# Attention stage of a fused vision block, its two steps written out in another order across five engines

## The chip, the cores and the metric

The program runs on the eight cores of one Trainium2 chip. Each core works on four of the 32 images and none talks to another. The metric is the device time of the slowest core in microseconds. Engines are named as in the profile: PE is TensorE's matmul, PEld its weight load, DVE is VectorE, ACT is ScalarE, POOL is GpSimd, SP issues the DMAs.

## The reference

Only the first of three parts, the attention that makes tokens, is touched, together with the seam to the second part (a state-space scan):

```python
x = features.reshape(b, c, h, s, w, s)                      # s = 4: patches of n = 16 pixels
reduce_feats = x.mean((3, 5)).reshape(b, c, hw).transpose(0, 2, 1)
unf = x.transpose(0, 1, 2, 4, 3, 5).reshape(b, c, hw, n).transpose(0, 2, 3, 1)
q = _ln(reduce_feats, ln_q_w, ln_q_b) @ Wq.T
kv = _ln(unf, ln_kv_w, ln_kv_b) @ Wkv.T                     # 64 channels, 8 heads
attn = jax.nn.softmax(jnp.einsum('bhpd,bhpnd->bhpn', q * scale, k), axis=-1)
aggre = jnp.einsum('bhpn,bhpnd->bhpd', attn, v)
h = reduce_feats + aggre @ proj_w.T + proj_b
...
h = h + scan_block(_layernorm(h))       # forward scan, norm, backward scan, plus conv and gelu
h = h + experts(_layernorm(h))          # 16 experts, each token weighed by its best two
```

## The kernel before

**Tiling.** Channels lie on partitions, two images side by side (2 x 64 = 128). A step is two images, so there are two steps, s = 0 and 1. A step's pixels are 128 x 4096 (16 pixels of each of 256 patches), in four chunks of 1024 columns. On PSUM two slots of two banks carry key chunks, value chunks and spread probabilities in turn; `rows` (two banks) carries sums over channels, four quarters of the patches on four groups of 32 partitions.

**What a step does.** The pixel mean `rf` is summed (DVE L367 to L373 for step 0; POOL L234 to L242 for step 1) and squared on ACT (L274). PE takes mean and mean square (`pre_q`, L579, L580) and projects the query (L583); ACT L284, DVE L411, ACT L289 and L291 make the inverse deviation; DVE multiplies (L416) and adds the bias (L419), which gives q. PE sums the pixels and their squares over channels (L547, `pre_sum`, `pre_sum_squares`), which gives the deviation of each pixel (ACT L297, DVE L424, ACT L301, L303). PE projects key chunks (`project`, L599), DVE multiplies each by q (`weigh_k`, L433) and PE sums these over each head's channels (L547, `sum_d`): the scores. DVE scales them (L498), takes the greatest (L500) and subtracts it (L503), ACT takes the exponential (L328), DVE sums (L513) and inverts (L516), POOL multiplies by the deviation (L250) and by the inverse sum (L253), ACT rounds to 16 bits (L339) and DVE makes the rest beside it (`split_prob`, L442). PE spreads the probabilities to the channels (L599 with `bsel`), DVE multiplies the values in quarters of the patches (`weigh_v`, L450) and adds the sixteen pixels in halves (`halve_v`, L458), PE projects (L644) and DVE adds to `h` (`finish`, L472). ACT moves value chunks from PSUM (L307).

**Order.** It is written out by hand. `schedule` calls `step` for s = 0, 1 and 2; in step s stand the front of step s (keys, values, scores) and the back of step s-1 (probabilities and output). Every engine takes its instructions in the order written, and waits on semaphores. The last call (s = 2) holds the output of step 0, the weighing of step 1's values, and the first part of the scan block ("tower"): norm of step 0's half (PE L790, L796, ACT L1024, L1030, L1032, DVE L1255), projections (L806, L814), `silu` and `softplus` on ACT (L1040, L1057 to L1065), then dt and dx on DVE (L994, L1001, L1005, L1009). dt goes to HBM and comes back spread to rows (DMA `dt_rows`), ACT makes decays of it (L1097), DVE makes inputs (`inject`, L1265, out of PE's L829 and L833) and scans (L1273). There are four runs of scans, then the experts (L895, L896, L904, L1128, L1220, L1382). ACT L1138 rounds the expert weights to 16 bits. On DVE `halve_last` (L465) halves step 1's last two quarters; POOL L259 halves the first two.

## Time and profile before

| | us |
|---|---|
| median of 3 runs (lowest to highest) | 300.04 (299.74 to 301.11) |
| the profiled execution's own time | 302.11 |
| its span, slowest core (core 2) | 300.1 |
| spans of the eight cores | 291.9 to 300.1 |
| busy on the slowest core: PE, DVE, ACT, POOL | 211.2, 216.4, 146.3, 160.6 |

The span is that of one core from its first to its last instruction. The profiled execution took 2.01 us more than its slowest span, and 2.07 us more than the median of the three runs. The attention stage fills about the first 97 us of the span, the scans about 105 to 235 us, and the experts the rest. Shares of busy time over the whole span average over these three.

### The profile page before, as it was taken

The numbers are of one execution on the slowest core, as the hardware profiler recorded it, in microseconds if no ns is written. First come the engines' busy times: TensorE is split into PE (matmuls) and PEld (weight loads), VectorE is DVE, ScalarE is ACT, GpSimd is POOL, SyncE is SP. The second block draws the span as 40 slices with busy tenths as digits, with TensorE's granted clock in tenths as the row PEclk, the third lists the DMA queues.
The fourth block names the chain that finished last, engine by engine and source line by source line (L and its number), as shares of the span: only waits on it lengthen the run. The fifth ranks groups of instructions, "written<-read, shape, count | busy, mean of one in ns | idle before, by whom it ended". The sixth has DMA issues, their size and how long they took to land.

```text
span 300.1 us, 2627 instructions; the slowest of 8 cores (291.9 to 300.1 us)
## 1 busy us (share of the span) xinstructions
PE 211.2 (70%) x800; PEld 73.1 (24%) x804; DVE 216.4 (72%) x231; ACT 146.3 (49%) x218; POOL 160.6 (54%) x100
## 2 busy tenths in 40 slices
PE   0098998895367866557954959477625489999993
PEld 0072242332023511111411233012200023333331
DVE  0737457778986587999998879979999635844442
ACT  3411675322627449795693368743830028333330
POOL 0018006003330036798649943999983736888882
PEclk9999999798576885958795889759855589999998
DMA  7999100000000598599806991389501822466600
GB/s 186 348 293 319 49 0 0 0 1 0 1 2 0 157 224 196 135 180 226 177 35 128 201 238 47 93 185 246 125 0 63 204 87 72 145 192 186 196 5 17
DMA packets 12145, 37.22 MB, mean 124 GB/s; under 512 B 1348, under 2 KB 3684, under 8 KB 11876
## 3 DMA queue, kind: packets, MB, share of 16 engines
q1 hardware_dynamic: 12132, 37.06, 48.0%
q8 instruction: 6, 0.10, 0.1%
q14 instruction: 7, 0.06, 0.1%
HBM read 34.11 MB, written 1.38 MB: 118 GB/s over the span
## 4 chain that ended last, share of the span: by engine, by line
PE 31%; DVE 30%; DMA 13%; issue 11%; ACT 8%; POOL 4%; SPq 1%; POOLq 0%; DVEq 0%; ACTq 0%
DMA arena<-dt_rows 9%; DVE arena L1273 6%; PE psum L904 6%; PE psum L895 5%; DVE psum L1265 5%; PE psum L599 5%; PE psum L896 4%; DMA arena<-in_xin 3%; DVE arena L458 3%; DVE arena L450 2%; DVE arena L419 2%; PE psum L547 2%; POOL arena L1201 1%; PE psum L852 1%; ACT arena L1097 1%
## 5 line engine op out<-in xcount | busy, mean ns | idle before, releaser
L1201 POOL TENSOR_TENSOR arena<-arena 128x1024 f32<-128x1024 f32 (+1 forms) x36 | 75.7, 2116 | 39.5 <-DVE arena L1273 38.1
L1273 DVE TENSOR_TENSOR_SCAN arena<-arena,psum 128x1024 f32<-128x1024 f32 (+1 forms) x36 | 73.3, 2045 | 5.2 <-ACT arena L1097 1.5
L1097 ACT ACTIVATE arena<-arena,neg_a 128x510 f32<-128x510 f32 x64 | 41.8, 709 | 28.7 <-DMA arena<-dt_rows 28.4
L1220 POOL TENSOR_TENSOR arena<-arena 128x512 f32<-128x512 f32 x32 | 40.5, 1269 | 14.8 <-ACT arena L1128 14.8
L1265 DVE TENSOR_TENSOR psum<-psum,arena 128x1024 f32<-128x1024 f32 x32 | 38.8, 1213 | 4.2 <-PE psum L829 2.9
L1128 ACT ACTIVATE arena<-psum 128x512 f32<-128x512 f32 x32 | 19.0, 598 | 39.4 <-PE psum L896 39.3
L1382 DVE TENSOR_TENSOR arena<-psum,arena 128x512 f32<-128x512 f32 x32 | 21.9, 689 | 20.4 <-POOL arena L1220 19.3
L852 PE MATMUL psum<-arena,pack 128*32 128x512 f32 x128 | 28.4, 856 | 10.9 <-POOL arena L1201 10.8
L833 PE MATMUL psum<-arena,rsel 96*128 96x512 bf16 x48 | 18.5, 474 | 17.0 <-DVE arena L1273 14.1
L895 PE MATMUL psum<-arena 128*128 128x512 f16 x64 | 25.5, 398 | 4.7 <-DVE arena L1273 4.7
L896 PE MATMUL psum<-arena 128*128 128x512 f16 x64 | 25.3, 395 | 0.0
L904 PE MATMUL psum<-arena,w 128*64 128x256 f32 x128 | 20.6, 404 | 1.6 <-DVE arena L1382 1.6
L250 POOL TENSOR_TENSOR arena<-arena 128x1024 f32<-128x1024 f32 x2 | 4.7, 2360 | 29.1 <-ACT arena L328 29.1
L599 PE MATMUL psum<-arena,wk_folded 128*128 128x512 f32 x32 | 17.1, 679 | 3.5 <-DVE arena L433 3.5
L829 PE MATMUL psum<-arena,psel 128*128 128x512 bf16 x44 | 14.2, 468 | 7.0 <-POOL arena L1009 4.1
L814 PE MATMUL psum<-arena,pack 128*128 128x512 f32 x24 | 15.5, 752 | 3.9 <-ACT arena L1040 2.6
L599 PE MATMUL psum<-arena,wv_folded 128*128 128x512 f32 x32 | 16.8, 663 | 1.2 <-ACT arena L307 0.7
L307 ACT ACTIVATE arena<-psum 128x1024 f32<-128x1024 f32 x8 | 8.2, 1021 | 17.7 <-PE psum L599 17.7
L234 POOL TENSOR_TENSOR arena<-arena 128x2048 f32<-128x2048 f32 x1 | 4.5, 4523 | 20.6 <-DMA arena<-in_xin 20.6
L450 DVE TENSOR_TENSOR arena<-psum,arena 128x1024 f32<-128x1024 f32 x8 | 9.5, 1211 | 3.8 <-PE psum L599 3.8
L555 PE MATMUL psum<-arena,pack 128*128 128x128 f32 x6 | 1.6, 447 | 15.0 <-DVE arena L380 15.0
L895 PEld LDWEIGHTS psum<-arena 128*128 128x128 f16 x64 | 6.4, 100 | 22.8 <-ACT arena L1128 8.5
(168 smaller groups left out, 325.8 us busy)
## 6 DMA issues: line engine op xcount, KB each, us to landing
arena<-dt_rows SPq DMA_DIRECT2D x32, 512.0 KB, 8.0
arena<-d_rows SPq DMA_DIRECT2D x14, 512.0 KB, 4.0
arena<-in_xin SPq DMA_DIRECT2D x8, 512.0 KB, 10.5
w_raw<-in_wmoe SPq DMA_DIRECT2D x1, 2048.0 KB, 20.4
arena<-arena SPq DMA_DIRECT2D x12, 128.0 KB, 7.1
pack<-in_params SPq DMA_DIRECT2D x1, 1178.0 KB, 15.8
dt_rows<-arena SPq DMA_DIRECT2D x4, 256.0 KB, 2.3
arena<-d_rows SPq DMA_DIRECT2D x4, 256.0 KB, 3.7
```

The source lines that it names most:

```text
L599: mm = pe.matmul(dst[:, b * BANK:(b + 1) * BANK], weights, source[:, b * BANK:(b + 1) * BANK], start=True, stop=True)
L852: mm = pe.matmul(t.y_bank[r % 2][32 * m:32 * m + 32, :], p("ysel", 32 * j, 32), wide(t.state, 4 * quad + m, 1), start=False, stop=(j == 3))
L895: pe.matmul(bank[n % len(bank)], t.w_high[:, at:at + HID], t.tokens[j], start=True, stop=False)
L896: pe.matmul(bank[n % len(bank)], t.w_low[:, at:at + HID], t.tokens[j], start=False, stop=True).then_inc(S(name), 1)
L904: mm = pe.matmul(t.y_bank[j][64 * q:64 * q + 64, 0:T], core.w3[:, 64 * e:64 * e + 64], t.hidden[n % HIDDENS][:, q * T:(q + 1) * T], start= ...
L1097: act.activation(by_seq(wide(t.decay, n, 1))[:, :, 1:T], by_seq(wide(t.landing, n, 1))[:, :, 1:T], ACT.Exp, scale=core.neg_a[:, at:at + 1] ...
L1128: act.activation(t.act_h[n % ACTS], t.h1_bank[n % 2], ACT.Silu).then_inc(S("h1_act"), 1)
L1201: pool.tensor_tensor(part, part, t.cm[r % 2].unsqueeze(1).to_broadcast([128, w, WIDE]), ALU.mult).then_inc(S("ch"), w)
L1220: pool.tensor_tensor(part, part, wide(t.landing, n, 1), ALU.mult).then_inc(S("act_d"), 1)
L1265: dve.tensor_tensor(pair, pair, t.bm[r % 2].unsqueeze(1).to_broadcast([128, 2, WIDE]), ALU.mult).then_inc(S("inject"), 2)
L1273: dve.tensor_tensor_scan(wide(t.state, n, w), wide(t.decay, n, w), wide(t.dx_bank, n, w), 0.0, ALU.mult, ALU.add)\
L1382: dve.tensor_tensor(t.hidden[n % HIDDENS], t.h2_bank[n % 4], t.act_h[n % ACTS], ALU.mult).then_inc(S("hidden"), 1)
```

## The change

It rewrites the schedule of the attention stage; arithmetic and tile sizes stay, but for four things: the query's bias, the number of halvings on GpSimd, where the expert weights are rounded, and a second buffer for the probabilities.

- **SP**: the early parameters (weights of the attention, 483 KB) are issued ahead of the pixels.
- **Query bias**: DVE now scales the query in PSUM (L434), and ACT adds the bias on the way to SBUF (L329). Before, DVE added it from SBUF to SBUF (L419).
- **PE**: key chunks of step 0 start as pixels arrive. `slot_uses` lists what uses the two PSUM slots in which order; the values of step 0 follow its keys, then three key chunks of step 1, then the spreading of step 0's probabilities with the fourth key chunk between, then step 1's values, and step 1's probabilities last.
- **DVE**: step 0's output is complete (halvings, `finish(0)`) ahead of step 1's weighing of values, and dt and dx (L1006 to L1021) stand between the halvings of step 1.
- **POOL** halves five quarters (three of step 0, two of step 1), DVE the other three.
- **ACT** rounds the expert weights in four pieces in the last run of scans (L1155) and takes part in the scan block's first norm ahead of rounding step 1's probabilities.
- `project_xi` "b" and "c" of the first run come ahead of `finish(1)` on PE.

```diff
+            sp.dma_start(core.pack[:, 0:EARLY], params[:, 0:EARLY]).then_inc(S("params_in"), 16)
             load_pixels(0)
-            sp.dma_start(core.pack[:, 0:EARLY], params[:, 0:EARLY]).then_inc(S("params_in"), 16)
...
+    slot_uses = (uses("k", 0, 0, 1, 2, 3) + uses("v", 0, 0, 1, 2, 3) + uses("k", 1, 0, 1, 2) + uses("p", 0, 0, 1) + uses("k", 1, 3)
+                 + uses("p", 0, 2, 3) + uses("v", 1, 0, 1, 2, 3) + uses("p", 1, 0, 1, 2, 3))
+    slot_freed = {"v": "v_out", "k": "kq", "p": "av"}
...
+            mean(1, 1)
+            weigh_prob(0)
+            for c in range(EARLY_HALVES[0]):
+                halve_early(0, c)
+            weigh_prob(1)
+            for c in range(EARLY_HALVES[1]):
+                halve_early(1, c)
             tower_gpsimd(pool, core, t, tower_sem)
...
+            def bias_q(s):
+                act.wait_ge(S("q_scaled"), s + 1)
...
+                act.activation(q, qb[:, 0:T], ACT.Identity, bias=q_bias).then_inc(S("q_out"), 1)
...
-                dve.tensor_tensor(q, qb[:, 0:T], q_rstd, ALU.mult).then_inc(S("q_scaled"), 1)
-                dve.wait_ge(S("q_scaled"), s + 1)
-                dve.wait_ge(S("folded"), 1)
-                dve.tensor_scalar(q, q, q_bias, None, ALU.add).then_inc(S("q_out"), 1)
...
-    act.wait_ge(core.weights_in, 48)
-    act.activation(t.w_high, core.w_raw[:, :], ACT.Copy).then_inc(S("w_split"), 1)
...
+    def high_weights(i, n):
+        cols = slice(i * 2 * EXPERTS * HID // n, (i + 1) * 2 * EXPERTS * HID // n)
+        act.wait_ge(core.weights_in, 48)
+        act.activation(t.w_high[:, cols], core.w_raw[:, cols], ACT.Copy).then_inc(S("w_high"), 1)
```

What the diff doesn't tell by itself is the order on each engine. DVE before, from the last weighing of step 0's values to the first halving of step 1's (L450 weighs values, L458 halves, L442 splits probabilities, L472 adds to `h`, L1255 is the scan block's first norm, L465 halves; dt and dx, L994 to L1009, come after the rest of the halvings and a second L472):

```order
L450 TENSOR_TENSOR arena<-psum,arena 128x16x64
L458 TENSOR_TENSOR arena<-arena 128x2048
L458 TENSOR_TENSOR arena<-arena 128x1024
L458 TENSOR_TENSOR arena<-arena 128x512
L458 TENSOR_TENSOR arena<-arena 128x256
L442 SCALAR_TENSOR_TENSOR arena<-arena,pack 128x1024
L450 TENSOR_TENSOR arena<-psum,arena 128x16x64
L472 TENSOR_TENSOR h<-psum,h 128x256
L450 TENSOR_TENSOR arena<-psum,arena 128x16x64 x3
L1255 SCALAR_TENSOR_TENSOR x_norm<-psum,arena 128x256
L465 TENSOR_TENSOR arena<-arena 128x8x128
```

The same engine now, from the centring of step 1's scores (L498; L473 and L480 halve, L502 sums the exponentials, L487 is `finish(0)`, L457 splits, L465 weighs values, L1006 is dt):

```order
L498 TENSOR_TENSOR arena<-arena 128x1024
L473 TENSOR_TENSOR arena<-arena 128x1024
L473 TENSOR_TENSOR arena<-arena 128x512
L473 TENSOR_TENSOR arena<-arena 128x256
L502 TENSOR_REDUCE arena<-arena 128x64
L487 TENSOR_TENSOR h<-psum,h 128x256
L508 RECIPROCAL arena<-arena 128x64
L1285 SCALAR_TENSOR_TENSOR x_norm<-psum,arena 128x256
L457 SCALAR_TENSOR_TENSOR arena<-arena,pack 128x1024
L465 TENSOR_TENSOR arena<-psum,arena 128x16x64 x4
L480 TENSOR_TENSOR arena<-arena 128x8x128
L1006 TENSOR_TENSOR arena<-arena 128x512
```

Three of step 0's four halvings moved into the exponential of step 1 (the first stands three rows higher), and dt moved from behind all of step 1's halvings to behind the first.

ACT around the exponential of step 0's scores, before (L328 is the exponential, L307 moves values, L279 writes the base of `h`, L270 squares pixels of step 1):

```order
L307 ACTIVATE arena<-psum 128x1024
L279 ACTIVATE h<-arena,cols 128x256
L270 ACTIVATE arena<-arena 128x1024
L307 ACTIVATE arena<-psum 128x1024
L328 ACTIVATE arena<-arena 128x1024
L270 ACTIVATE arena<-arena 128x1024
```

and now (L316 is the exponential, L312 moves values, L279 and L289 belong to the query of step 1):

```order
L312 ACTIVATE arena<-psum 128x1024
L279 ACTIVATE arena<-arena 128x256
L289 ACTIVATE arena<-psum 128x256
L316 ACTIVATE arena<-arena 128x1024
L312 ACTIVATE arena<-psum 128x1024
```

Three value chunks moved from ahead of the exponential to behind it.

PE at the program's start, before (L555 to L558 fold the norm's weights, L579 to L583 are `pre_q`, L599 projects keys, L547 sums pixels):

```order
L555 MATMUL psum<-arena,pack 128x128 x3
L557 MATMUL psum<-pack 128x1
L558 MATMUL psum<-pack 128x1
L579 MATMUL psum<-arena,pack 128x256
L580 MATMUL psum<-arena,pack 128x256
L583 MATMUL psum<-arena,wq_folded 128x256
L563 MATMUL psum<-cols,pack 128x1
L599 MATMUL psum<-arena,wk_folded 128x512 x4
L547 MATMUL psum<-arena,pack 32x512 x8
```

and now (L605 to L609 are `pre_q`, L626 projects, L572 sums):

```order
L580 MATMUL psum<-arena,pack 128x128 x3
L582 MATMUL psum<-pack 128x1
L583 MATMUL psum<-pack 128x1
L626 MATMUL psum<-arena,wk_folded 128x512 x2
L572 MATMUL psum<-arena,pack 32x512 x8
L605 MATMUL psum<-arena,pack 128x256
L606 MATMUL psum<-arena,pack 128x256
L609 MATMUL psum<-arena,wq_folded 128x256
L626 MATMUL psum<-arena,wk_folded 128x512 x2
L572 MATMUL psum<-arena,pack 32x512 x8
```

One key chunk and the pixel sums moved ahead of the query's matmuls.

## Rows read from the trace of the kernel before

**Rows 1.** Spans and mean granted TensorE clock by core.
```profile
core 2: 300.1 us, clock 0.831
die 0 (median of its cores): 295.8 us, clock 0.851
```

**Rows 2.** Stretches of core 2: length, busy us (instructions) per engine, clock, DMA, GB/s.
```profile
72.00:86.00 14.00, 7.53 (x12) 2.39 (x12) 12.70 (x10) 5.47 (x3) 4.09 (x2) 0.51 0.00 1
...
93.00:99.00 6.00, 5.41 (x8) 2.35 (x8) 2.64 (x5) 3.60 (x7) 0.00 (x0) 0.50 0.11 44
...
150.00:175.00 25.00, 15.97 (x57) 3.71 (x54) 22.39 (x16) 14.58 (x24) 18.82 (x12) 0.80 0.63 133
```

**Rows 3.** DMA issues: tensor, queue, count, KB each, us from issue to landing.
```profile
pack<-in_params SPq DMA_DIRECT2D x1, 483.0 KB, 10.6
```

**Rows 4.** Timeline of core 2: start, us, engine, line, operation, idle time before.
```profile
2.60 0.57 SPq L216 DMA_DIRECT2D pack<-in_params  x1
...
10.65 2.55 DVE L367 TENSOR_TENSOR arena<-arena 128x1024 f32<-128x1024 f32 x2 [1.66 <-DMA arena<-in_xin]
...
21.08 4.52 POOL L234 TENSOR_TENSOR arena<-arena 128x2048 f32<-128x2048 f32 x1 [20.64 <-DMA arena<-in_xin]
...
21.50 4.25 DVE L419 TENSOR_SCALAR arena<-arena,cols 128x256 f32<-128x256 f32 x1
...
25.86 2.36 DVE L433 TENSOR_TENSOR arena<-psum,arena 128x1024 f32<-128x1024 f32 x2
...
27.14 1.98 PE L599 MATMUL psum<-arena,wk_folded 128*128 128x512 f32 x4 [1.06 <-DVE arena L433]
...
29.05 1.92 PE L547 MATMUL psum<-arena,pack 128*32 128x512 f32 x16
...
37.36 1.22 DVE L498 TENSOR_TENSOR arena<-psum,arena 128x1024 f32<-128x1024 f32 x1 [2.83 <-PE psum L547]
```

**Rows 5.** Timeline of core 0, the bias of the first query.
```profile
22.23 0.35 DVE L419 TENSOR_SCALAR arena<-arena,cols 128x256 f32<-128x256 f32 x1
```

**Rows 6.** Timeline of core 2, from centring to the second query.
```profile
40.59 1.23 DVE L503 TENSOR_TENSOR arena<-arena 128x1024 f32<-128x1024 f32 x1
...
44.57 1.06 ACT L328 ACTIVATE arena<-arena 128x1024 f32<-128x1024 f32 x1
...
50.06 2.33 DVE L419 TENSOR_SCALAR arena<-arena,cols 128x256 f32<-128x256 f32 x1
```

**Rows 7.** Timeline of core 2, DVE, step 1's scores to the first scans.
```profile
65.68 1.21 DVE L498 TENSOR_TENSOR arena<-psum,arena 128x1024 f32<-128x1024 f32 x1
66.93 1.90 DVE L500 TENSOR_REDUCE arena<-arena 128x64 f32<-128x1024 f32 x1
...
76.65 5.97 DVE L458 TENSOR_TENSOR arena<-arena 128x2048 f32<-128x2048 f32 x4
82.53 1.28 DVE L442 SCALAR_TENSOR_TENSOR arena<-arena,pack 128x1024 f16<-128x1024 f16 x1
84.94 1.22 DVE L450 TENSOR_TENSOR arena<-psum,arena 128x1024 f32<-128x1024 f32 x1 [1.13 <-PE psum L599]
...
95.18 0.42 DVE L472 TENSOR_TENSOR h<-psum,h 128x256 f32<-128x256 f32 x1 [1.32 <-PE psum L644]
96.35 0.69 DVE L994 TENSOR_TENSOR arena<-arena 128x512 f32<-128x512 f32 x1 [0.75 <-ACT arena L1065]
...
105.88 1.23 DVE L1265 TENSOR_TENSOR psum<-psum,arena 128x1024 f32<-128x1024 f32 x1 [1.39 <-PE psum L829]
...
119.20 2.29 DVE L1273 TENSOR_TENSOR_SCAN arena<-arena,psum 128x1024 f32<-128x1024 f32 x1 [1.46 <-ACT arena L1097]
```

**Rows 8.** Timeline of core 2, POOL, second probabilities and early halvings.
```profile
75.68 2.35 POOL L253 TENSOR_TENSOR arena<-arena 128x1024 f32<-128x1024 f32 x1 [1.93 <-DVE arena L516]
...
86.24 1.27 POOL L259 TENSOR_TENSOR arena<-arena 128x512 f32<-128x512 f32 x1 [8.22 <-DVE arena L450]
```

**Rows 9.** Timeline of core 2, ACT, the rounding of the expert weights.
```profile
79.55 3.61 ACT L1138 ACTIVATE arena<-w_raw 128x4096 f16<-128x4096 f32 x1
```

More of the change, by code:

```diff
@@ L168, in attention_and_tower @@
     rstd = [core.take(CH) for _ in range(2)]
-    prob = core.take(CH)
+    prob = [core.take(CH) for _ in range(STEPS)]
     gain = core.take(CH)
@@ L538, in _ @@
+            halve_v(0, 3)
+            sum_exp(1)
+            finish(0)
+            invert_den(1)
+            tower_first(0)
+            split_prob(1)
+            for c in range(KCH):
+                weigh_v(1, c)
+            halve_first(1)
+            tower_first(1)
+            halve_v(1, 1)
+            tower_first(2)
+            halve_v(1, 2)
+            halve_v(1, 3)
+            tower_first(3)
+            finish(1)
             tower_rest()
@@ L1187, in tower_scalar, with first @@
-    for e in range(EXPERTS):
-        silu_hidden(EXPERTS + e)
+    def high_weights(i, n):
+        cols = slice(i * 2 * EXPERTS * HID // n, (i + 1) * 2 * EXPERTS * HID // n)
+        act.wait_ge(core.weights_in, 48)
+        act.activation(t.w_high[:, cols], core.w_raw[:, cols], ACT.Copy).then_inc(S("w_high"), 1)
+    def first(k):
+        if k == 0:
+            square(0)
+        if k == 1:
+            inverse_root(0)
+        if k == 2:
+            act.preload_act_table_set("silu_and_others")
+            silu_xi(0)
+            act.preload_act_table_set("natural_log_exp_and_others")
+        if k == 3:
+            softplus(0)
+            split(0)
+            square(1)
+            inverse_root(1)
@@ new lines, in rest @@
+    def rest():
+        for r in range(4):
+            for k in range(PAIRS):
+                decay(r, k)
+                at = ACT_AT[r]
+                if k == at.get("square"):
+                    square(r + 1)
+                if k == at.get("root"):
+                    inverse_root(r + 1)
+                if k == at.get("silu"):
+                    act.preload_act_table_set("silu_and_others")
+                    if r == 0:
+                        silu_z(0)
+                    silu_xi(r + 1)
+                    silu_z(r + 1)
+                    act.preload_act_table_set("natural_log_exp_and_others")
+                if k == at.get("softplus"):
+                    softplus(r + 1)
+                if k == at.get("parts"):
+                    split(r + 1)
+                if k in at.get("high_weights", ()):
+                    high_weights(k, len(at["high_weights"]))
+            if r == 0:
+                gelu()
+        act.preload_act_table_set("silu_and_others")
+        ratio_tanh(0)
+        tokens_high(0)
+        dispatch_out(0)
+        for e in range(EXPERTS):
+            silu_hidden(e)
+            if e == ACT_LAST["square"]:
+                square(5)
+            if e == ACT_LAST["root"]:
+                act.preload_act_table_set("natural_log_exp_and_others")
+                inverse_root(5)
+                act.preload_act_table_set("silu_and_others")
+            if e == ACT_LAST["tokens"]:
+                tokens_high(1)
+            if e == ACT_LAST["ratio"]:
+                ratio_tanh(1)
+            if e == ACT_LAST["dispatch"]:
+                dispatch_out(1)
+        for e in range(EXPERTS):
+            silu_hidden(EXPERTS + e)
@@ L1191, in tower_gpsimd @@
+    return first, rest
 def tower_gpsimd(pool, core, t, S):
@@ L1386, in add_experts, with first @@
         dve.tensor_tensor(half(h, j), t.y_bank[j][:, 0:T], half(h, j), ALU.add).then_inc(S("y_added"), 1)
[L1388 to L1389 removed]
+    def first(k):
+        if k == 0:
+            scale(0)
+        if k == 1:
+            add_dt(0)
+            times_xi(0)
+        if k == 2:
+            part_rest(0)
+        if k == 3:
+            part_low(0)
     def rest():
[L1392 to L1395 removed]
         scale(1)
```

482 lines of the change are left out of this document (207 added, 275 removed).

## The prediction

> **What bounds the kernel now.** I read three views, in this order. The spans by core first: the slowest core stands 4.3 us over the median of its die and has the lower clock [rows 1], so a part of the metric is the clock that its TensorE gets. Then the busy time by stretches. From 150 to 175 us DVE is busy 22.4 of 25 us [rows 2]: the scans are DVE's, and the change takes nothing from them. What it can win has to be won before the first scan and be carried to the end as a shift. In the attention stage no engine is full: from 72 to 86 us PE is busy 7.5 of 14 us and runs at about half its clock, 0.51 [rows 2]. So the third view is the timeline of that stage, with the eye on who waits for whom. Four waits stand out. (1) The first query is held up: its bias is an addition over 256 columns that takes 4.25 us beside POOL's sum of 4.52 us, and 0.35 us on core 0, where it got in ahead of that sum [rows 4, 5]. The same again at 50.06: 2.33 us [rows 6]. (2) The first exponential begins at 44.57, though the centring ended at 41.82 [rows 6]; ACT was working off value chunks. (3) DVE's split of step 1's probabilities (82.53) stands behind four halvings of step 0 that end there [rows 7]. (4) dt (96.35) stands behind all of step 1's halvings and its output [rows 7].
>
> **The change part by part**, cut at five events that both programs have. Times are those of the profiled execution, core 2, full clock if nothing else is said. A 256-column step takes 0.42 us, as L472 [rows 7], and each hand-over some 0.04.
>
> *Start to the first weighing of keys, now at 25.86* [rows 4]. The parameters landed at 2.60 + 10.6 = 13.2, behind four pixel chunks [rows 3, 4]. Those five transfers are the same in sum, so the last pixel chunk now lands at about 13.2 and the weights early. DVE's first addition waits for the second chunk (about 10.6), the five short copies of the folded weights follow (0.8), then two additions of 1.25 and two short ones (1.1): 16.3, squared on ACT 16.7. PE takes from 12.6 on a key chunk (1.98) and the pixel sums (1.92) [rows 4]: free at 16.5, or at 20.4 if the clock is still half; I take 18.9, since the first matmuls here follow a long idle time. Two mean matmuls (1.0), then six steps of 0.45: 22.6. The bias is now ACT's, out of PSUM, and doesn't meet POOL. Gain 3.3; bounds 1.5 and 4.
>
> *To the scaled scores of step 0, 25.86 to 37.36: 11.5* [rows 4]. Half of this was PE working alone between two pairs of products. Now chunk 1 and the pixel sums are done before. Left are four products and the variance, five times 1.18 (half of L433's 2.36), a wait of 0.3 for chunk 3, the rest of a value chunk on PE (0.4) and the sums over heads (1.92): 8.5. Gain 3.0.
>
> *To the scaled scores of step 1, 37.36 to 65.68: 28.3* [rows 4, 7]. The exponential follows its centring at once (wait 2, 2.75 us) and the second bias of 2.33 goes. In return DVE becomes the bound: from scores to scores it now holds 4.4 (scale, maximum, centring), 3.3 (sum, inverse, query), then ten operations of 1.15 (four products, four weighings, split, variance) and 1.0 of late folding, together 20.2, and idles some 4.9 until step 1's first key chunk, which stands on PE behind step 0's last value chunk. So 25.1, gain 3.2; bounds 1.5 (one group of matmuls at half clock) and 4.5.
>
> *To the first weighing of step 1's values, 65.68 to 84.94: 19.3* [rows 7]. Scale, a quarter's halving, maximum, centring: 1.2 + 0.7 + 1.9 + 1.2 = 5.1. Exponential 1.1, POOL's product 2.4; meanwhile DVE does one halving and then waits for POOL, because two SBUF operands and a POOL instruction don't go together: L458's four took 5.97 where 2.2 + 1.2 + 0.7 + 0.4 are their own, and the 1.4 more is the time to the end of L253 at 78.03 [rows 7, 8]. After it 0.7 + 0.4, the sum of exponentials 1.9, output 0.4, inverse 0.55: 12.7. POOL again 2.35, rounding 1.1, split 1.28 [rows 7], spreading 0.5: 18. Ahead of the rounding ACT now has the scan block's norm, which hangs on a value chunk, a centring and a variance on PE. At half clock these three are 3 us longer, and PE has just stood still behind DVE. The stretch from 72 to 86 is the nearest row and it is at half clock [rows 2], so I take 20.5: **a loss of 1.2**; bounds +1.5 and -2.
>
> *To dt, 84.94 to 97.04 (96.35 + 0.69): 12.1* [rows 7]. Four weighings, one halving, dt: 4 x 1.15 + 1.25 + 0.7 = 6.6 if ACT has `softplus` ready, which it has by half a microsecond. At half clock spreading takes 1.2 us a quarter beside the projections between, and the weighings come every 2.5 us: 8.2. I take 7.9, gain 4.2; bounds 3.9 and 5.5.
>
> *To the first `inject`, 97.04 to 105.88: 8.8* [rows 7]. It gets longer. Behind dt still stand the halvings, output, norm of the second half, and PE's four projections of it ahead of dx's spreading: 3.5 + 1.1 + 3.2 + 1.8 + 1.4 = 11.0, and 13.5 at half clock. Before, this chain ran beside dt and dx; now it is the last to end. I take 12.8, a loss of 4.0; bounds -2.2 and -4.7.
>
> Sum to there: 3.3 + 3.0 + 3.2 - 1.2 + 4.2 - 4.0 = 8.5. Then the scan at 119.20 waited 1.46 for a decay [rows 7], that is for dt's way through HBM. dt now leaves some 11 us ahead of the first `inject` instead of 8.8, so that wait goes: **8.5 + 1.4 = 9.9**.
>
> *What costs nothing.* Rounding the expert weights (3.61 [rows 9]) lay in ACT's idle time and goes in four pieces into the last run of scans. ACT is busy 14.6 of 25 us in the scans [rows 2]; should its decays come late there, 2 us at most. Five quarters are halved on POOL: 1.27 each [rows 8], against 0.6 on DVE (half of one of the halvings of 1.2). POOL had been idle 8.22 us before the first [rows 8], and the last one ends before DVE needs it. A page of the Trainium skill speaks against this part: GPSIMD Engine Reference, section Engine selection, holds VectorE about twice as fast for two-input elementwise work and sends such work there. The rows agree on the speed. By that rule five quarters cost 3.2 us more, and the time would be 293.3; by the rows they run where POOL is idle, and it stays 290.1.
>
> **The time.** The profiled execution, 302.1, would be 292.2. It lies 2.07 over the median, 300.04, from which the same 9.9 gives **290.1 us**. Core 0 didn't meet wait 1 and gains some 3.9 less, but its span is 292.8, so it doesn't become the slowest.
>
> **Rivals.**
> *The clock holds.* PE stays at full clock through the sparse stretch. Then the three middle values go to their good ends: 2.5 + 1.3 + 1.8 = 5.6 more, 284.5. For it: the dense order of keys and values before. Against: PE waits for DVE over the whole second exponential. 12%.
> *The second chain eats more.* A group or two of step 1's matmuls fall to half clock (1.7 each), and the last four terms come at their bad ends (0.8 + 0.3 + 0.7): 3.5 to 5 less, 293.6 to 295.1. For it: PE's pauses while DVE weighs. 13%.
> *Slower than before.* PE falls to half clock already in step 1's dense stretch, because it waits there for slots that DVE and ACT free one at a time. Between step 0's and step 1's scores and behind them stand eleven groups of 1.7 us (four keys, four values, three sums), each then 1.7 longer. DVE's 4.9 us of idle time hide two or three; the others lie on the path, 8 x 1.7 = 14: 304. It decides from six groups on. For it: 0.51 with 7.5 of 14 us busy [rows 2]. Against: eleven groups in some 27 us make PE busier than that. 5%. The Trainium skill, TensorE: Matmul & The Clock Gate, section HAM oscillation, tells of kernels in which pauses between bursts throttle every burst; the row of 72 to 86 agrees that it happens here.
> *It doesn't do what it says.* If the parameters landed no earlier than 10.6, nothing would change, as DVE waits for the second chunk anyway; if they still landed at 13.2, folding would end at 15.5 and the forecast be 1.5 us worse. That lies inside the range.
>
> **Chances.** Forecast (287.5 to 293.5) 70%, the two cases beside it 12% and 13%, slower 5%. The range from 284 to 296 takes in all bounds but the last case. A measurement of this kernel tells about 0.5%, 1.5 us, from no change. Faster by more than that 0.93, within it 0.02, slower 0.05.
>
> **What would show it.** In the profile after: first weighing of keys near 22.6 on all cores, with no long operation beside POOL's first sum; scaled scores near 31 and 56.5; the exponential within 0.1 us of its centring; a halving on DVE that waits for POOL; the weighing of step 1's values from about 77; dt at 85 with PE's clock near 0.5 around it; the first `inject` at 97.4, released by PE; no wait of the fifth scan for a decay; from there on the same distances. I am wrong if step 1's scores come later than 60, or if the scans' own stretch grows, through ACT's four pieces or otherwise.

## The result, and the profile after

| | before | after |
|---|---|---|
| median of 4 runs, us (lowest to highest) | 299.89 (299.37 to 301.11) | 290.21 (289.7 to 291.75) |
| ratio, 95% interval | | 0.969 (0.9665 to 0.9716) |
| the profiled execution's own time | 302.11 | 291.75 |
| its slowest core, span | core 2, 300.1 | core 4, 289.7 |
| mean of the eight spans | 295.1 | 286.2 |

The forecast was 290.1. The spans and clocks of the profiled execution after, by core (answers to [rows 1]):

```profile
core 0: 287.3 us, clock 0.851
...
core 4: 289.7 us, clock 0.835
...
core 6: 282.1 us, clock 0.867
```

The timeline of core 4 after from the start to the scaled scores of step 0 (answers to [rows 4]; columns as there):

```profile
5.31 0.29 DVE L396 TENSOR_SCALAR arena<-pack 128x128 f32<-128x128 f32 x1 [5.31 <-DMA pack<-in_params]
...
12.74 3.76 PE L626 MATMUL psum<-arena,wk_folded 128*128 128x512 f32 x4 [4.40 <-DVE cols L407]
...
16.43 1.93 PE L572 MATMUL psum<-arena,pack 128*32 128x512 f32 x16
...
21.22 0.43 DVE L434 TENSOR_TENSOR psum<-psum,arena 128x256 f32<-128x256 f32 x1 [0.93 <-ACT arena L296]
...
21.69 0.47 ACT L329 ACTIVATE arena<-psum,cols 128x256 f32<-128x256 f32 x1 [0.50 <-DVE psum L434]
...
22.27 2.35 DVE L448 TENSOR_TENSOR arena<-psum,arena 128x1024 f32<-128x1024 f32 x2 [0.61 <-ACT arena L329]
...
23.04 4.56 POOL L237 TENSOR_TENSOR arena<-arena 128x2048 f32<-128x2048 f32 x1 [22.59 <-DMA arena<-in_xin]
```

The parameters are there at 5.3 instead of 13.2, and PE starts at 12.7 at half its later pace (four products in 3.76 us where L626 takes 1.88 from 19.69 on; the clock column reads 1.00 there and does not show it). The bias takes ACT 0.47 us (L329). On core 4 POOL's sum begins only behind it; on cores 0, 1, 2, 6 and 7 the sum is already under way, and L329 takes 0.47 or 0.48 us all the same. The second part, DVE of core 4 from step 1's scores to the first scans (answers to [rows 7]):

```profile
30.95 1.22 DVE L492 TENSOR_TENSOR arena<-psum,arena 128x1024 f32<-128x1024 f32 x1 [2.38 <-PE psum L572]
...
43.22 1.23 DVE L448 TENSOR_TENSOR arena<-psum,arena 128x1024 f32<-128x1024 f32 x1 [3.87 <-PE psum L626]
...
56.19 1.23 DVE L492 TENSOR_TENSOR arena<-psum,arena 128x1024 f32<-128x1024 f32 x1 [0.33 <-PE psum L572]
...
61.01 4.42 DVE L473 TENSOR_TENSOR arena<-arena 128x1024 f32<-128x1024 f32 x3
...
73.11 0.42 DVE L1285 SCALAR_TENSOR_TENSOR x_norm<-psum,arena 128x256 f32<-128x256 f32 x1 [5.08 <-ACT arena L1044]
...
76.48 3.58 DVE L465 TENSOR_TENSOR arena<-psum,arena 128x1024 f32<-128x1024 f32 x3 [1.13 <-PE psum L626]
...
83.78 0.68 DVE L1006 TENSOR_TENSOR arena<-arena 128x512 f32<-128x512 f32 x1
...
97.88 1.23 DVE L1295 TENSOR_TENSOR psum<-psum,arena 128x1024 f32<-128x1024 f32 x1 [1.75 <-PE psum L840]
...
109.87 2.29 DVE L1303 TENSOR_TENSOR_SCAN arena<-arena,psum 128x1024 f32<-128x1024 f32 x1
```

Scaled scores stand at 30.95 and 56.19, the first weighing of step 1's values at 76.48, dt ends at 84.46, the first `inject` begins at 97.88. The fourth scan, which waited 1.46 us for a decay before, begins at 109.87 without a wait. (The prediction calls it the fifth; the row at 119.20 is the fourth.) Between them, POOL's last product for step 1's probabilities and their rounding on ACT, core 4:

```profile
68.17 2.34 POOL L253 TENSOR_TENSOR arena<-arena 128x1024 f32<-128x1024 f32 x1 [3.02 <-DVE arena L508]
```

```profile
72.99 1.04 ACT L322 ACTIVATE arena<-arena 128x1024 f16<-128x1024 f32 x1
```

How PE stood beside it, in stretches of core 4 after (answers to [rows 2]: length, busy us of PE, PEld, DVE, ACT and POOL, clock, DMA):

```profile
16.00:60.00 44.00, 41.42 (x180) 16.19 (x180) 30.93 (x38) 22.17 (x32) 17.50 (x9) 1.00 0.40 125
64.00:70.00 6.00, 4.51 (x7) 2.24 (x8) 4.03 (x4) 0.00 (x0) 2.98 (x2) 0.51 0.00 0
70.00:75.00 5.00, 3.02 (x9) 1.23 (x7) 1.36 (x2) 4.00 (x6) 0.52 (x1) 0.84 0.02 5
75.00:80.00 5.00, 4.13 (x8) 1.39 (x9) 3.87 (x4) 2.30 (x3) 2.22 (x2) 0.50 0.00 0
80.00:88.00 8.00, 3.06 (x7) 1.09 (x5) 6.57 (x10) 4.78 (x8) 0.33 (x2) 0.92 0.09 33
88.00:94.00 6.00, 4.96 (x10) 2.85 (x10) 1.41 (x3) 1.61 (x4) 0.00 (x0) 0.50 0.85 187
```

From 16 to 60 PE is 94% busy and never below full clock; from 60 to 90 the granted clock changes five times between its two levels.

For the experiments it helps to have one table. It gives, for the profiled run of each kernel, the mean over the eight cores of the start of an event, read from the timelines (us), and beside it the medians of all runs:

| kernel | first key weighing | scores 0 | scores 1 | first inject | fourth scan | median | ratio to before, 95% |
|---|---|---|---|---|---|---|---|
| before | 25.2 | 37.2 | 64.4 | 103.4 | 118.0 | 299.89 | |
| after | 22.0 | 30.7 | 56.0 | 96.5 | 108.5 | 290.21 | 0.969 (0.9665 to 0.9716) |
| e1_bias_dve | 25.5 | 35.6 | 60.8 | 101.2 | 113.2 | 294.56 | 0.9857 (0.9815 to 0.9899) |
| e2_before_bias_act | 22.3 | 35.8 | 60.6 | 99.0 | 113.8 | 295.53 | 0.9854 (0.9825 to 0.9883) |
| e10_sum_waits | 22.3 | 31.1 | 56.4 | 96.5 | 108.5 | 288.87 | 0.9651 (0.9612 to 0.969) |
| e3_params_late | 27.3 | 36.0 | 61.2 | 101.0 | 113.0 | 293.88 | 0.9823 (0.9792 to 0.9853) |
| e11_before_two | 23.9 | 37.4 | 62.3 | 100.6 | 115.2 | 295.43 | 0.987 (0.9836 to 0.9904) |
| e4_halves_dve | 22.8 | 31.5 | 56.7 | 99.4 | 111.4 | 290.77 | 0.972 (0.9691 to 0.975) |
| e8_dt_late | 22.2 | 30.9 | 56.1 | 97.2 | 109.5 | 290.54 | 0.9695 (0.9651 to 0.9739) |
| e6_round_first | 22.4 | 31.1 | 56.3 | 95.9 | 107.8 | 289.44 | 0.9656 (0.9619 to 0.9693) |
| e7_weights_gap | 22.7 | 31.4 | 56.6 | 96.0 | 108.0 | 289.5 | 0.9654 (0.9614 to 0.9694) |
| e5_warm | 22.6 | 31.3 | 56.6 | 92.3 | 104.3 | 285.11 | 0.9517 (0.948 to 0.9553) |
| e9_warm_gap | 22.4 | 31.1 | 56.3 | 92.0 | 104.0 | 286.56 | 0.958 (0.9533 to 0.9627) |
| e12_both | 22.3 | 31.1 | 56.4 | 92.1 | 104.1 | 285.81 | 0.9497 (0.9443 to 0.9551) |

Each ratio is to runs of the kernel before on the same chip. The ratios leave out the runs in which the cores of a die ran slower at a lower granted clock, while the medians take in all runs; without those, e8, e9 and e12 have medians of 289.65, 286.11 and 285.61.

Two things limit what small differences in this table say. The kernels that are the same as the one after up to the first weighing (e4 to e9) still have it anywhere from 22.0 to 22.8, so lengths between events tell more than the events. And from the fourth scan to its end a core of these runs takes between 174.8 and 180.9 us, and the slowest core is mostly one with a long rest. So a difference at the fourth scan need not show in the median: e11 stands 1.4 us behind e2 there, and their medians are equal.

### The profile page after: what moved, and what is told of

Its sections match the earlier page's. It is cut to its first block, busy times and chain, and to the rows that moved or that the text cites. A ratio compares the mean times of both kernels' runs of the same rounds, so it can differ in the third digit from the quotient of the medians.

```text
span 289.7 us, 2644 instructions; the slowest of 8 cores (282.1 to 289.7 us)
## 1 busy us (share of the span) xinstructions
PE 209.4 (72%) x804; PEld 73.5 (25%) x804; DVE 208.4 (72%) x229; ACT 147.9 (51%) x223; POOL 165.1 (57%) x103
## 4 chain that ended last, share of the span: by engine, by line
PE 34%; DVE 22%; DMA 18%; issue 12%; ACT 5%; POOL 4%; SPq 2%; POOLq 1%; DVEq 0%; ACTq 0%
DMA arena<-dt_rows 11%; DVE psum L1295 6%; PE psum L626 6%; DMA arena<-in_xin 6%; PE psum L915 6%; PE psum L906 5%; PE psum L907 4%; DVE arena L1303 4%; PE psum L817 2%; DVE arena L473 2%; PE psum L572 2%; PE psum L807 2%; ACT arena L1109 2%; POOL arena L237 2%; DMA dt_rows<-arena 2%
## 5 line engine op out<-in xcount | busy, mean ns | idle before, releaser
L1250 POOL TENSOR_TENSOR arena<-arena 128x512 f32<-128x512 f32 x32 | 40.5, 1271 | 14.1 <-ACT arena L1140 14.1
L863 PE MATMUL psum<-arena,pack 128*32 128x512 f32 x128 | 27.0, 812 | 10.1 <-POOL arena L1231 10.0
L906 PE MATMUL psum<-arena 128*128 128x512 f16 x64 | 25.2, 394 | 4.7 <-DVE arena L1303 4.7
L907 PE MATMUL psum<-arena 128*128 128x512 f16 x64 | 25.0, 391 | 0.0
L915 PE MATMUL psum<-arena,w 128*64 128x256 f32 x128 | 20.5, 404 | 1.6 <-DVE arena L1412 1.6
L626 PE MATMUL psum<-arena,wk_folded 128*128 128x512 f32 x32 | 16.6, 661 | 4.4 <-DVE cols L407 4.4
L840 PE MATMUL psum<-arena,psel 128*128 128x512 bf16 x48 | 15.4, 474 | 5.9 <-POOL arena L1021 3.3
L237 POOL TENSOR_TENSOR arena<-arena 128x2048 f32<-128x2048 f32 x1 | 4.6, 4559 | 22.6 <-DMA arena<-in_xin 22.6
L258 POOL TENSOR_TENSOR arena<-arena 128x512 f32<-128x512 f32 x5 | 6.3, 1273 | 18.0 <-DVE arena L465 18.0
L626 PE MATMUL psum<-arena,wv_folded 128*128 128x512 f32 x32 | 16.2, 653 | 0.0
L825 PE MATMUL psum<-arena,pack 128*128 128x512 f32 x24 | 14.5, 702 | 1.2 <-ACT arena L1073 1.2
L312 ACT ACTIVATE arena<-psum 128x1024 f32<-128x1024 f32 x8 | 8.1, 1016 | 12.5 <-PE psum L626 12.5
L275 ACT ACTIVATE arena<-arena 128x1024 f32<-128x1024 f32 x8 | 8.2, 1051 | 9.9 <-DMA arena<-in_xin 8.5
L844 PEld LDWEIGHTS psum<-arena,rsel 96*128 96x128 bf16 x48 | 3.5, 103 | 37.1 <-DVE arena L1303 25.1
```

The costliest lines, as they stand in the source:

```text
L626: mm = pe.matmul(dst[:, b * BANK:(b + 1) * BANK], weights, source[:, b * BANK:(b + 1) * BANK], start=True, stop=True)
L844: pe.matmul(wide(t.dx_bank, n, 1), core.rsel[:, 128 * j:128 * j + 128], t.rows[r % 2][0:96, m * WIDE:(m + 1) * WIDE], start=True, stop=Tru ...
L863: mm = pe.matmul(t.y_bank[r % 2][32 * m:32 * m + 32, :], p("ysel", 32 * j, 32), wide(t.state, 4 * quad + m, 1), start=False, stop=(j == 3))
L906: pe.matmul(bank[n % len(bank)], t.w_high[:, at:at + HID], t.tokens[j], start=True, stop=False)
L907: pe.matmul(bank[n % len(bank)], t.w_low[:, at:at + HID], t.tokens[j], start=False, stop=True).then_inc(S(name), 1)
L915: mm = pe.matmul(t.y_bank[j][64 * q:64 * q + 64, 0:T], core.w3[:, 64 * e:64 * e + 64], t.hidden[n % HIDDENS][:, q * T:(q + 1) * T], start= ...
```

## Experiments on the query bias

**e1_bias_dve**: the kernel after with the bias back on DVE.

```
-                dve.tensor_tensor(qb[:, 0:T], qb[:, 0:T], q_rstd, ALU.mult).then_inc(S("q_scaled"), 1)
+                dve.tensor_tensor(q, qb[:, 0:T], q_rstd, ALU.mult).then_inc(S("q_scaled"), 1)
+                dve.wait_ge(S("q_scaled"), s + 1)
+                dve.wait_ge(S("folded"), 1)
+                dve.tensor_scalar(q, q, q_bias, None, ALU.add).then_inc(S("q_out"), 1)
...
-            bias_q(0)
...
-            bias_q(1)
```

> The kernel after, with the query bias of both steps back on VectorE, out of SBUF, behind the scaling. Theory A (the order alone avoids GpSimd's sum): the collision of [rows 6] was 4.25 us because the bias stood late, behind dt's weights; here the scaling ends at 20.6 to 22.1 on the eight cores and the sum of GpSimd (L237) begins at 20.6 to 23.0, so the bias escapes on the cores where the pixels come late and meets the sum on the others; the first key weighing stays at 22.3 or goes to about 25.5 to 26 by core, and the whole run is longer by 0 to 3 us. The bias of the second step falls into VectorE's wait of 3.87 us for the first key chunk and costs nothing. Theory B (the move of the bias is the gain): first weighing 25.5 to 26 on nearly all cores, run +3 us or more (293 to 294). Theory C: the order gave all of the 3.3 us, run +0.3.

Measured: 294.56, so theory B; the order alone saves nothing here. Seven cores met the sum, one did not. DVE and POOL of core 2, then of core 5, timelines of e1:

```profile
22.42 4.53 POOL L237 TENSOR_TENSOR arena<-arena 128x2048 f32<-128x2048 f32 x1 [21.98 <-DMA arena<-in_xin]
...
22.86 4.24 DVE L435 TENSOR_SCALAR arena<-arena,cols 128x256 f32<-128x256 f32 x1
...
27.21 2.36 DVE L449 TENSOR_TENSOR arena<-psum,arena 128x1024 f32<-128x1024 f32 x2
...
28.58 5.37 PE L627 MATMUL psum<-arena,wk_folded 128*128 128x512 f32 x8 [3.67 <-DVE arena L449]
```

```profile
20.29 0.36 DVE L435 TENSOR_SCALAR arena<-arena,cols 128x256 f32<-128x256 f32 x1
20.46 4.62 POOL L237 TENSOR_TENSOR arena<-arena 128x2048 f32<-128x2048 f32 x1 [20.01 <-DMA arena<-in_xin]
```

The same instruction takes 4.24 us when POOL began 0.44 us ahead of it, and 0.36 when it began 0.17 ahead of POOL. On core 2 it ends at 27.10, POOL's sum at 26.95. There is a second price, in the stretches of core 2 in e1:

```profile
26.00:28.00 2.00, 0.00 (x0) 0.00 (x0) 1.90 (x2) 1.61 (x2) 1.92 (x2) 1.00 0.96 347
28.00:30.00 2.00, 1.42 (x2) 0.64 (x3) 2.00 (x4) 0.00 (x0) 1.92 (x2) 0.72 1.15 369
30.00:32.00 2.00, 2.00 (x4) 0.82 (x3) 0.76 (x1) 1.17 (x2) 0.73 (x1) 0.50 0.73 226
```

PE stood still for 3.67 us and then ran at half clock, so the scores of step 0 came 10.4 us behind the first weighing on core 2, where core 1, whose PE paused for 2.60 us and kept its clock, needed 8.7. The second bias takes about 2.35 us here as before, but the scores of step 1 follow those of step 0 by 25.24 us, as in the kernel after: it falls into DVE's wait of 3.87 us and costs nothing, as expected.

**e10_sum_waits**: e1 with POOL's sum held back until the bias is done.

```
                 pool.wait_ge(S("rf_sum"), s)
+                pool.wait_ge(S("q_out"), s)
                 x = xt[par]
```

> The kernel of e1_bias_dve (query bias on VectorE), in which GpSimd's first sum for the next step's mean (L237) waits until the bias of step 0 is done. In e1 the bias started 0 to 1.5 us behind the start of that sum on seven cores and took 3.2 to 4.7 us, and 0.36 on core 5, where it came first. Theory A (the two engines meet: an instruction of VectorE between two tiles of SBUF waits out one of GpSimd): with the sum held back 1 to 2 us the bias takes 0.35 us on all eight cores, first key weighing at 21 to 22.5, and the run is back at 290 to 291. Theory B (a VectorE bias out of SBUF is slow at this place for another reason, or the delayed sum is late for the second step's query): it stays at 293 to 295.

Measured: theory A. The first bias takes 0.35 us on all eight cores and the time is 288.87, 1.1 under the range expected (e12 below asks whether that is a gain of its own). DVE and POOL of core 1 in e10; the last row is the second bias, which begins 0.17 us behind POOL's product for step 0's probabilities (2.37 us from 40.27):

```profile
22.81 0.35 DVE L436 TENSOR_SCALAR arena<-arena,cols 128x256 f32<-128x256 f32 x1
23.27 2.36 DVE L450 TENSOR_TENSOR arena<-psum,arena 128x1024 f32<-128x1024 f32 x2
23.33 4.57 POOL L238 TENSOR_TENSOR arena<-arena 128x2048 f32<-128x2048 f32 x1 [22.89 <-DVE arena L436]
...
40.44 2.35 DVE L436 TENSOR_SCALAR arena<-arena,cols 128x256 f32<-128x256 f32 x1
```

So one `wait_ge` does as much as moving the bias. The products right behind it run beside POOL's sum at their usual 2.36 us: they take one operand out of PSUM. The page SBUF — State Buffer of the Trainium skill, section Who interferes with whom, says that of a VectorE operation that needs the port pair shared with GpSimd and a GpSimd operation, the one that starts first holds it to its end; the three excerpts agree, 4.24 against 0.36 and 0.35 us.

**e2_before_bias_act**: the kernel before, with `bias_q` of both steps on ACT behind `pre_q_rstd(0)` and behind `pre_x_square(s + 1)`, and L419 gone.

> The kernel before, with only the query bias of both steps moved to ScalarE, read from PSUM. Theory A (the bias behind GpSimd's sum was the whole delay at the start): first key weighing at 21.9 to 22.3 instead of 25.86 on the cores that met it, no change on the two that did not (cores 0 and 4); the second bias on ScalarE costs nothing; every later stage keeps its length, since that delay lies on the chain of all: 296 to 297 us in place of 300, and the cores lie closer together. Theory B (something else is late next: the key's weights, the scores' weights or the rounding of the folded matrix): 299 to 300.

Measured: 295.53, theory A with a twist. The first weighing is at 21.3 to 23.1 on all cores as said, but half of that 2.9 us is lost again by the scores of step 0 (35.8 against 37.2), where PE alone sets the pace. The gain comes back between the two scores: 24.8 us on every core, where the kernel before takes 26.6 on five of its cores. The 1.8 between them is about the second bias, 2.33 or 2.34 us beside POOL on all eight cores, where 0.35 is its own. On cores 2, 5 and 6 the stretch took 28.2 to 28.3, since the clock fell besides (0.66 from 55 to 60 us on core 2). My expectation that moving the second bias costs and gains nothing was wrong in the old order: there it is worth as much as the first.

## Experiments on the parameters

**e3_params_late**: the kernel after, its first parameters again behind the pixels of step 0.

```
-            sp.dma_start(core.pack[:, 0:EARLY], params[:, 0:EARLY]).then_inc(S("params_in"), 16)
             load_pixels(0)
+            sp.dma_start(core.pack[:, 0:EARLY], params[:, 0:EARLY]).then_inc(S("params_in"), 16)
```

> The kernel after, with the pixels of step 0 issued ahead of the parameters, as before. Theory A (the parameters' place alone gives 1.5 to 3 us): in the new order VectorE scales the weights first and so stands until the parameters land at about 13.2 us, then has 7.9 us of work left to the first key weighing beside what it needs of the projections: first weighing 24 to 25.2, run 292 to 293. Theory B (the parameters were never late for the chain, as the first weighing waits for the query): 22.3 as in the kernel after, 290.

Measured: theory A, but dearer: first weighing at 27.3 in the mean, 5.3 later, and 293.88. The start of core 4 in e3:

```profile
14.31 0.28 DVE L396 TENSOR_SCALAR arena<-pack 128x128 f32<-128x128 f32 x1 [14.31 <-DMA pack<-in_params]
...
18.24 3.78 PE L626 MATMUL psum<-arena,wk_folded 128*128 128x512 f32 x4 [0.91 <-DVE cols L407]
...
21.95 2.95 PE L572 MATMUL psum<-arena,pack 128*32 128x512 f32 x16
```

From the parameters to the first key matmul are 3.9 us (scaling on DVE 0.7, folding on PE 2.3, the copies 0.8; the pixel sum of 1.22 runs beside PE's folding), and then PE works for 6.6 us, most of it at half its later pace (3.78 us for what takes 1.88 from 26.23 on), ahead of the query's matmuls. I had counted 7.9 us from the landing at 13.2 with DVE's work in mind, not PE's.

**e11_before_two**: e2 with the same two lines of the DMA queue swapped, the parameters first.

> The kernel before, with two parts of the change: the query bias on ScalarE (as e2_before_bias_act) and the parameters issued ahead of the pixels; its order of work stays. Theory A (the parameters' place needs the new order: VectorE here takes the pixels' sums first, and these come later by the parameters' transfer): 295 to 296, no gain over e2's 295.5. Theory B (the parameters' place is worth what e3 lost without it, 3.7 us, in any order): 291.5 to 292.5.

Measured: theory A, 295.43 against e2's 295.53. First weighing 1.6 us later than in e2, since DVE's sums of the pixels come first in its order and the pixels land later. The same edit is worth 3.7 us (293.88 to 290.21) in one order and nothing in the other. So of the 9.7 us of the whole change, bias and parameters in the old order give 4.2 (299.58 to 295.43 on one chip); the other 5.5 need the new order of work. By the table the new order gains 6.3 up to step 1's scores (62.3 to 56.0), loses 2.2 from there to the first `inject`, and gains 2.6 up to the fourth scan, where the wait for the decay goes.

## Experiments on the halvings, on dt and on the rounding

**e4_halves_dve**: all halvings on DVE.

```
-EARLY_HALVES = (3, 2)
+EARLY_HALVES = (0, 0)
```

> The kernel after, with all quarters of the values halved on VectorE, none on GpSimd. Theory A (each engine does what it has time for): step 0 has three halvings more ahead of its centring or between its scores and the first key weighing of step 1, some 0.6 us each, less GpSimd's wait: +1.5 us in step 0, and +1.0 in step 1, where VectorE stands before the weighing: 292 to 293. Theory B (GpSimd holds VectorE up on their common port as long as it works): without its halvings VectorE's own run faster, 289.5 to 290.5, no difference. Theory C: it is faster by 1 to 2 us, 288 to 289.

Measured: 290.77, between A and B by the median. Step 0 pays nothing ahead of step 1's scores (25.23 us from scores to scores as in the kernel after); DVE's first halving behind them takes 2.28 instead of 0.68 us (L480 in both), and the weighing of step 1's values comes 1.8 us later behind the scores in the mean. At the first `inject` it is 2.9 late by the means, of which 0.8 stand already at the first weighing, ahead of all that the edit touches; 2.1 are the halvings'. Of the metric 0.6 is left, and the intervals touch. DVE of core 7 in e4:

```profile
56.09 1.22 DVE L493 TENSOR_TENSOR arena<-psum,arena 128x1024 f32<-128x1024 f32 x1 [0.32 <-PE psum L573]
57.24 2.28 DVE L480 TENSOR_TENSOR arena<-arena 128x2048 f32<-128x2048 f32 x1
```

**e8_dt_late**: on DVE, `tower_first(1)` to `(3)` behind `finish(1)` in place of among the halvings.

> The kernel after, with VectorE's dt, its product and its splitting of step 0 behind the halvings and the output of step 1 (dt no longer among the halvings). Theory A (dt early is worth what the time from dt to the first inject lost): dt ends about 4 us later on VectorE, the output of step 1 about 2.5 us earlier; the parts of dt leave for their spreading some 3.5 us later, so the first inject is 1 to 3 us later: 291 to 293. Theory B (the first inject waits for the norm and projections behind the output of step 1, not for dt's parts): 1 to 2 us faster, 288 to 289.

Measured: 290.54, no difference, between the two theories. dt ends 4.0 us later (87.0 against 83.0), and the first `inject` comes only 0.7 later: it hangs on the output and norm of the second half, which in turn come earlier. A wait of the fourth scan for its decay is back on four cores (0.81, 1.47, 0.17 and 0.35 us on cores 3, 4, 5 and 6), where the kernel before has 1.46 to 2.40 on all eight. DVE of core 4 in e8:

```profile
88.06 0.68 DVE L1006 TENSOR_TENSOR arena<-arena 128x512 f32<-128x512 f32 x1
...
98.46 1.23 DVE L1295 TENSOR_TENSOR psum<-psum,arena 128x1024 f32<-128x1024 f32 x1 [1.69 <-PE psum L840]
...
111.78 2.29 DVE L1303 TENSOR_TENSOR_SCAN arena<-arena,psum 128x1024 f32<-128x1024 f32 x1 [1.47 <-ACT arena L1109]
```

**e6_round_first**: on ACT `prob_high(1)` ahead of `tower_first(0)`; on DVE `split_prob(1)` and `weigh_v(1, 0)` ahead of `tower_first(0)`; on PE the spreads 0 and 1 ahead of `tower_first(2)`.

> The kernel after, with step 1's probabilities rounded on ScalarE ahead of the norm of the tower's first run, VectorE's splitting and first weighing ahead of the norm's scaling, and TensorE's first two spreads ahead of the input projection. Theory A (the rounding stood 2.4 us behind the norm): first value weighing at 18 us from the scaled scores instead of 20.3; dt follows the norm later, so of the 2.3 us about 1 is left at the first inject: 289. Theory B (the norm chain to dt is as long as the weighing): no gain or a loss of up to 1 us, 290 to 291.

Measured: first value weighing 18.0 us behind the scores (20.0 in the mean after), dt 0.3 earlier, 289.44. Of 2.1 us, 1.0 is left at the first `inject`, counted from the scores, and 0.8 in the median, with overlapping intervals: not shown in the time, but in the stages theory A's 1 and not the loss of B.

**e7_weights_gap**: the four roundings (L1155) in ACT's wait of 7 us ahead of `v_out(1, 3)`.

> The kernel after, with the four roundings of the expert weights, which stand in the last run of the tower, in ScalarE's wait of 7.06 us for the last value chunk of step 1. Theory A (as forecast: they cost nothing where they stand): 290.2 within 0.5. Theory B (ScalarE is late in the last run): 1 to 2 us faster, 288.2 to 289.2.

Measured: 289.5 (0.7 lower, intervals overlap); the run with e5's clock, e9 below, has no gain of it. What it is ahead of the kernel after stands ahead of the first `inject`, where the roundings never stood; from the fourth scan to the end its cores take 177.3 us in the mean, against 177.7 with the roundings there. That they cost nothing in the last run of scans stands within 0.4 by these means, and within 0.7 by the medians.

## Experiments on the clock

**e5_warm**: products that nobody reads, in PE's idle stretches.

```
+            def warm(n, bank=small):
+                for _ in range(n):
+                    pe.matmul(bank, core.psel[:, 0:128], core.psel[:, :], start=True, stop=True)
...
             project_v(1, 2)
+            warm(14)
             finish(0)
             project_v(1, 3)
             tower_first(0)
+            warm(3)
             tower_first(1)
+            warm(12)
             tower_first(2)
...
             tower_first(4)
+            pe.wait_ge(S("av"), KCH * STEPS)
+            warm(18, core.bank(0))
             finish(1)
```

> The kernel after, with matrix products that nobody reads (128x512 bf16, written to a free bank) in TensorE's idle stretches: 14 ahead of the output of step 0, 3 and 12 around the tower's first norm, 18 between the last probability spread and the output of step 1. They lengthen nothing else, since TensorE waits there. Theory A (the half clock is what the empty stretches cost): with the clock held, scaled scores of step 1 to first value weighing 18 to 18.5 us instead of 20.3 (the output, the values and the norm take 1.22, 3.62, 1.06 us at half clock and about half of that at full), weighing to dt 6.5 instead of 8.0 on the cores that have 8.0, dt to first inject 10 to 10.5 instead of 13.4; together 5.5 to 7 us: 283 to 285. Theory B (ScalarE's table loads, GpSimd's product and the transfers of dt set these stretches): under 2 us, 288 to 290.

Measured: 285.11, 5.1 less than the kernel after; theory A, 0.1 above its range. Stretches of core 2 in e5, and three of its rows (columns as above):

```profile
64.00:70.00 6.00, 4.68 (x18) 2.00 (x15) 4.70 (x4) 1.30 (x2) 2.97 (x2) 1.00 0.00 0
...
75.00:80.00 5.00, 4.03 (x11) 1.66 (x13) 4.97 (x5) 3.54 (x5) 2.57 (x3) 1.00 0.00 0
...
88.00:94.00 6.00, 5.17 (x23) 2.79 (x21) 3.75 (x6) 3.22 (x6) 0.00 (x0) 1.00 1.06 220
```

```profile
62.16 2.97 PE L626 MATMUL psum<-psel 128*128 128x512 bf16 x13
...
66.14 0.70 PE L666 MATMUL psum<-arena,pack 128*128 128x256 f32 x2 [1.01 <-DVE arena L473]
...
66.68 1.88 PE L630 MATMUL psum<-arena,wv_folded 128*128 128x512 f32 x4
```

The clock is 1.00 from 16 to 94 us on this core and on all others but core 4, where it is 0.50 from 88 to 90. On every core the scores to weighing take 17.7 us (after: 19.0 to 20.3), weighing to the end of dt 6.48 (6.48 to 8.0). dt to the first `inject` takes 11.5 (13.0 to 14.0), and 12.2 on core 4; I had expected 10 to 10.5. What sets the rest of these stretches no run here separates. The cores also come closer together, 278.5 to 284.0 instead of 282.1 to 289.7. The Trainium skill, TensorE: Matmul & The Clock Gate, section HAM oscillation, tells of pauses that leave each burst of matmuls at half speed; the alternation of 0.51, 0.84 and 0.50 above agrees, and filling the pauses ended it.

**e9_warm_gap** and **e12_both** are meant as faster versions: e5 with e7's roundings, and e5 with e10's bias and wait.

> The kernel of e5_warm with the expert weights' rounding in ScalarE's wait for the last value chunk, as in e7_weights_gap: meant as a faster version. With the clock held that wait is 4.85 us instead of 7.06 and the four roundings take 3.9, so they still fit ahead of the last value chunk. Theory A (the two gains, 5.1 and 0.7, stand apart): 284.0 to 285.0. Theory B (the gap is too short, or e7's 0.7 was the clock): 285 to 286.

> The kernel of e5_warm (clock held) with the bias on VectorE and GpSimd's sum held back, as in e10_sum_waits: meant as the fastest version. In the profiled runs e10's stages are those of the kernel after within 0.2 us, while its median was 1.3 us lower (288.9 against 290.2). Theory A (e10's 1.3 us is scatter between chips and runs): 285 to 285.5, as e5_warm. Theory B (it is a gain of its own): 283.5 to 284.

Measured: 286.56 and 285.81. Neither adds anything to e5; their intervals touch or cover that of e5_warm, so e7's and e10's small gains over the kernel after are not shown to be gains of their own. The fastest are e5_warm, 0.9517 (0.948 to 0.9553) of the kernel before, and e12_both, 0.9497 (0.9443 to 0.9551); the runs do not tell the two apart.

## Why the prediction was right, and where not

The terms below compare core 2 before with core 4 after, the slowest cores of the two profiled executions.

- **Sum.** Forecast 9.9 in the profiled execution, measured 302.11 - 291.75 = 10.4; in the medians 9.7. That the two are so close is partly luck. At the fourth scan, where my terms end, 9.3 are gained (119.20 to 109.87) and not 9.9. The other 1.1 come behind it, where I had put nothing ("the same distances"): the slowest core took 180.9 us from there to its end before and 179.8 after. The change itself did not shorten this rest: in the mean over the cores it went from 177.1 to 177.7.
- **Start to first weighing: gain 3.3**, measured 25.86 to 22.27, 3.6. All cores lie at 21.2 to 22.7. e10 shows the cause, POOL's sum, and e3 that the new order needs the early parameters to start as early as the old one.
- **Scores of step 0: 8.5**, measured 8.68. Confirmed with its mechanism: in e2, with the old order, the stretch is 13.2 to 13.7 as long as nothing delays the first weighing, so the 11.5 of core 2 before was itself shortened by that delay.
- **Between the scores: 25.1**, measured 25.24, DVE idle for 3.87 at step 1's first key chunk (I said 4.9). The number was right, but the step "the exponential follows at once, and in return DVE becomes the bound" is not what gained: e2, in the old order, has 24.8 on every core. What the stretch of 28.3 lost was the second bias and a fall of the clock, and the bias need not move for it: with it on DVE the new order takes 25.24 too (e1), as the 2.35 us fall into that wait. Moved bias and new order each remove the same loss, and they do not add. What the new order brings besides lies ahead of step 0's scores, 6.7 us (37.4 in e11, 30.7 after).
- **To the first value weighing: 20.5**, measured 20.29, a loss as forecast. The rounding stood behind the norm (72.99, though POOL's product was done at 70.51), PE was at half clock, and one halving waited out POOL's L250. e6 took away the first and e5 the second, and each alone shortened the stretch, by 2.1 and 2.3 us in the mean; the third stayed in both.
- **To dt: 7.9**, measured 7.98 on core 4 with the clock at 0.50, and 6.48 on the five cores (0, 1, 3, 6, 7) whose clock fell less or not at all: the half clock was worth 1.5 here, and in e5, without it, all eight cores have 6.48. That the clock would be near 0.5 around dt itself was wrong: it is 0.92 from 80 to 88.
- **dt to the first inject: 12.8**, measured 13.42. **Of the terms this is the one mis-sized most**, by 0.6: I put it between 11.0 and 13.5 and took a middle, while PE was at half clock for nearly the whole chain (0.50 from 88 to 94), as my own far end assumed. e5 shows the near end, 11.5 with the clock held.
- **The decay's wait: 1.4**, gone, with dt 13.4 us ahead of the first `inject` (I said 11). In e8 it is 10.1 ahead in the mean, and a part of the wait is back on four cores. That and 0.7 us at the first `inject` are all that the early dt is worth: gain 4.2 and loss 4.0 of the two terms are one chain, cut at dt.
- **What costs nothing.** The halvings on POOL: without them (e4) the stretch from step 1's scores to the first `inject` is 2.1 us longer and the median 0.6 more, with touching intervals, where the rule that sends such work to VectorE would have the kernel after at 293.3. The expert roundings: within 0.7 (e7).
- **The rival of late parameters, 1.5 us worse**, was mis-sized most: 3.7 (e3). I had folding done 2.3 us behind the landing, where 3.9 were needed, and left out that PE's work ahead of the query starts only then, at half its later pace.
- **The rival "the clock holds", 284.5**, needed a means of its own. With one (e5) it gives 285.1: the three middle terms and their good ends were sized about right.
- **"Core 0 doesn't become the slowest"** was the wrong argument. Core 4, which also escaped the collision before (291.9), is the slowest of the profiled run after: it gained 2.2 us where core 2 gained 11.7, and its clock went from 0.855 to 0.835. At the fourth scan it was 5.2 us earlier than before (115.04 to 109.87), and lost 2.9 of them behind it, where it took 179.8 us instead of 176.9; why on this core, these runs don't show. In the four runs after, four different cores (4, 5, 0 and 2) are the slowest, from 287.6 to 289.7.

## What to carry to other kernels

Where an instruction of VectorE out of SBUF takes many times its usual time, look at what GpSimd started just before it: holding back GpSimd's long one by a wait (e10) does the same as moving the short one. Don't price an edit by itself if the order decides who uses it: early parameters were worth 3.7 us in an order that begins with them, and nothing in one that does not. And where several chains end near each other, the pauses of TensorE cost twice, in waiting and in half clock behind them; filling them with idle products was worth more (5.1 us) than any further reordering tried.
